# Cross attention in a fused Perceiver block: values of three or four key tiles together, projections and maxima thinned in the slots that hold values

## The diff under test

The values no longer follow in groups of two tiles at t = 2, 4, ..., 12 and one at t = 0, but in groups of three at t = 3, 6, 9 and of four at t = 0 (those of the batch before). That makes four groups for a batch where there were seven. The pT ring gets a fifth buffer, and the ring of key pairs goes from three to two. The uses of a batch are no longer spread evenly over 13 slots; slots with values get half the share of the others.

```diff
--- before.py
+++ after.py
@@ -98,7 +98,7 @@
     ctx, V, x1, ident = s["ctx"], s["V"], s["x1"], s["ident"]
     HG = 4
     PAIRS = H // 2
-    PTR, QR, K2R, LEAD = 4, 3, 3, 2
+    PTR, QR, K2R, LEAD = 5, 3, 2, 2
     cH = sb("cH", [P, 2, KT, 512], F32R)
     cL = sb("cL", [P, 2, KT, 512], F32R)
     kHL = [sb(f"kHL{i}", [P, HG, TK + 1], F32R) for i in range(2)]
@@ -129,7 +129,7 @@
     v1 = V[1].rearrange("p t h e -> p (t h e)")
     xnT = v1[:, 0:KT * TOK].rearrange("p (k t) -> p k t", k=KT)
     wq = v1[:, KT * TOK:KT * TOK + KT * 4 * P].rearrange("p (k g f) -> p k g f", k=KT, g=4)
-    qD = pT
+    qD = pT[:, 0:HG, :]
     onehotb = near.rearrange("p a k -> p (a k)")[0:PARTS * BUCKETS, 0:NEAR + TQ - 1]
     m16 = m8[0:B, :]
     stats = s["stats2"]
@@ -183,6 +183,15 @@
 
         return [x for n in range(len(wide)) for x in wide[n:n + 1] + narrow[2 * n:2 * n + 2]]
 
+    def is_slot(g):
+        return 0 <= g < NKT * B
+
+    def values_in(g):
+
+        t = g % NKT
+        tiles = range(g - 4, g) if t == 0 else range(g - 3, g) if t in (3, 6, 9) else ()
+        return [n for n in tiles if is_slot(n)]
+
 
     MASK = [("mask", 0)]
     TURN = [[("turn", 2 * k + half) for k in range(KT)] for half in range(2)]
@@ -198,8 +207,11 @@
     for j in range(1, B):
         listed = list(uses_of(j))
         whole, done = sum(share for _, share in listed), 0.0
+        first = NKT * (j - 1) - LEAD
+        room = [1.0 if values_in(g) else 2.0 for g in range(first, first + NKT)]
+        upto = [sum(room[:n + 1]) / sum(room) for n in range(NKT)]
         for use, share in listed:
-            slots[NKT * (j - 1) - LEAD + int(NKT * done / whole)].append(use)
+            slots[first + next(n for n in range(NKT) if done / whole < upto[n])].append(use)
             done += share
     for b in range(B):
         slots[NKT * (b + 1) + 2].insert(0, (b, 0, "D", 0))
@@ -233,14 +245,6 @@
 
     def batch_tile(g):
         return g // NKT, g % NKT
-
-    def is_slot(g):
-        return 0 <= g < NKT * B
-
-    def values_in(g):
-
-        t = g % NKT
-        return [n for n in ((g - 1,) if t == 0 else (g - 2, g - 1) if t % 2 == 0 else ()) if is_slot(n)]
 
     def k2_unit(g):
```

## The computation

```python
# x: (16, 64, 256), ctx: (16, 1601, 256), mask: (16, 1, 1, 1601)
q = (layernorm(x) @ Wq.T).reshape(B, 64, 16, 16)
k = (ctx @ Wk.T).reshape(B, 1601, 16, 16)
v = (ctx @ Wv.T).reshape(B, 1601, 16, 16)
scores = einsum("bqhd,bkhd->bhqk", q, k) + bias       # relative position, per head
attn = softmax(where(mask, scores, -1e9), axis=-1)
out = einsum("bhqk,bkhd->bqhd", attn, v).reshape(B, 64, 256)
x = x + out @ Wo.T
...
```

## The kernel as it stood

| | |
|---|---|
| median of 3 runs | 1430.47 us (1429.4 to 1431.6) |
| the profiled execution | 1431.22 us, span 1429.4 us |
| busy over the span | PE 93%, DVE 65%, ACT 59%, POOL 44% |
| matmuls of values (L405) | x6656, 114.7 us busy |
| exponentials (L458) | x416, mean 775 ns |
| key copies (k<-kHL) | x192, 128.0 KB each, 2.4 us from issue to landing |
| granted TensorE clock, 150 to 750 us | 1.00 |

### One profiled run, no edit

One profiled execution on the slowest core, in us unless ns is written; L12 is line 12 of the kernel. 1 busy time (PEld: TensorE's weight loads), 2 busy tenths in 40 slices (PEclk: granted clock), 3 DMA queues, 4 the chain that ended last, 5 costly groups with the idle time before them and its releaser, 6 DMA issues. The chain is left out here.

```text
span 1429.4 us, 35940 instructions
## 1 busy us (share of the span) xinstructions
PE 1329.5 (93%) x14426; PEld 1129.9 (79%) x14426; DVE 934.2 (65%) x2482; ACT 848.6 (59%) x1562; POOL 634.6 (44%) x502
## 2 busy tenths in 40 slices
PE   6889999999999999999999957758899999999997
PEld 5578988898889888888988846647677777777775
DVE  7466677667666776676677335417966676667776
ACT  4357767767677677677776736655634444444432
POOL 2624333434343434433342024322257776777764
PEclk9989999999999999999999968779999999999998
DMA  4413223323323332333231260000011101110000
GB/s 127 120 49 86 73 74 80 86 71 76 80 76 79 77 81 74 78 80 81 72 79 48 51 227 2 1 1 1 1 60 59 56 5 60 60 59 1 1 1 30
DMA packets 70293, 86.47 MB, mean 60 GB/s; under 512 B 18304, under 2 KB 56944, under 8 KB 68848
## 3 DMA queue, kind: packets, MB, share of 16 engines
q1 hardware_dynamic: 70128, 84.18, 21.1%
HBM read 54.78 MB, written 3.15 MB: 41 GB/s over the span
## 5 line engine op out<-in xcount | busy, mean ns | idle before, releaser
L458 ACT ACTIVATE pT<-ps,mcols 128x512 f32<-128x512 f32 (+1 forms) x416 | 309.1, 775 | 94.1 <-PE ps L391 56.6
L514 POOL TENSOR_TENSOR cL<-ctx,cH 128x512 fp32r<-128x512 f32 (+1 forms) x64 | 123.0, 1921 | 440.3 <-ACT cH L417 358.4
L470 DVE TENSOR_TENSOR kHL<-ps,kHL 64x512 fp32r<-64x512 f32 (+2 forms) x256 | 146.5, 572 | 191.1 <-ACT kHL L430 186.6
L477 DVE CUSTOM_DVE_ANT_0 ps<-ps,mneg 128x512 f32<-128x512 f32 (+1 forms) x384 | 232.0, 650 | 33.7 <-PE ps L354 31.4
L390 PE MATMUL ps<-qh,kHL 128*128 128x256 f32 (+1 forms) x832 | 218.9, 286 | 0.1
L391 PE MATMUL ps<-q,k 128*128 128x256 f32 (+1 forms) x832 | 214.5, 281 | 0.0
L1498 ACT ACTIVATE f_part<-late_ps,f_gate 128x256 f32<-128x256 f32 x256 | 107.3, 471 | 164.4 <-PE late_ps L1616 164.4
L354 PE MATMUL ps<-kHL,qh 128*128 128x512 f32 (+2 forms) x512 | 174.7, 374 | 8.7 <-issue 5.2
L1457 POOL TENSOR_TENSOR f_acc<-f_acc,f_part 128x512 f32<-128x512 f32 x128 | 165.2, 1291 | 33.5 <-ACT f_part L1498 33.5
L1515 DVE SCALAR_TENSOR_TENSOR f_vh<-late_ps,f_gate,f_vh 128x128 f32<-128x128 f32 x448 | 155.2, 346 | 7.6 <-PE late_ps L1588 0.2
L390 PEld LDWEIGHTS ps<-qh,kHL 128*128 128x128 f32 (+1 forms) x832 | 153.7, 185 | 8.1 <-ACT pT L458 1.5
(11 more groups left out here) (201 smaller groups left out, 2927.6 us busy)
## 6 DMA issues: line engine op xcount, KB each, us to landing
k<-kHL SPq DMA_DIRECT2D x192, 128.0 KB, 2.4
ctx<-in_ctxT SPq DMA_DIRECT2D x32, 512.0 KB, 4.6
vraw<-in_vw SPq DMA_DIRECT2D x8, 1024.0 KB, 5.0
oraw<-in_ow SPq DMA_DIRECT2D x8, 1024.0 KB, 7.1
ctx<-in_ctxT SPq DMA_DIRECT2D x16, 321.0 KB, 3.8
ctx<-in_ctxT SPq DMA_DIRECT2D x16, 256.0 KB, 4.1
m<-in_mask SPq DMA_DIRECT2D x16, 200.1 KB, 4.0
q_store<-pT SPq DMA_DIRECT2D x2, 1024.0 KB, 4.9
```

What stands on the lines that cost most here:

```text
L458: act.activation(pT[0:kw, g % PTR, c], psS[0:kw, u % 3, :], ACT.Exp, bias=s["mcols"][0:kw, 1, t, b:b + 1], scale=s["mcols"][0:kw, 0, t, b: ...
L470: v.tensor_tensor(kHL[par][other, 2 * i + g, k0:k0 + w], bank(n)[rows, 0:w], kHL[par][rows, 2 * i + g, k0:k0 + w].bitcast(F32), ALU.subtra ...
L477: v.tensor_tensor_reduce(bank(n)[:, 0:w], bank(n)[:, 0:w], bias, 1.0, -3e38, ALU.add, ALU.max, mx[:, par, i, c:c + 1]).then_inc(maxed, 1)
L514: pool.tensor_tensor(cL[:, x % 2, :, 0:w], ctx[:, x % 2, :, 0:w], cH[:, x % 2, :, 0:w].bitcast(F32), ALU.subtract)\
```

## Timing with the edit

The kernel now needs 4.3% more time.

| | before | changed |
|---|---|---|
| median | 1430.47 us, then 1429.93 us beside the changed kernel | 1490.59 us (1487.25 to 1492.37) |
| ratio to before | | 1.0428, 95% interval 1.0406 to 1.0449 |
| span of the profiled execution | 1429.4 us | 1489.9 us |
| PE / DVE / ACT busy | 93% / 65% / 59% | 89% / 63% / 57% |

The kernel became slower by about 61 us; 1421 us was forecast, with 1431 us as the upper end. Busy time hardly moved on any engine (TensorE 1329.5 us before, 1332.0 us after), so the whole loss is idle time of TensorE.

The account below looks back on a forecast made before the run. The prediction took TensorE's own sequence to bound cross attention: 1430.5 us, less 14.9 for crossings, plus 4.5 for key-ring seams and 1 for denser slots, gave 1421 us, range 1412 to 1431 us.

Parts of the forecast that it names:

- TensorE bounds cross attention: Cross attention: TensorE busy 197.94 of 200 us, ScalarE 143.79, VectorE 138.26, so only shortening TensorE's own sequence counts.
- A crossing costs 0.31 us, all on the path: Going in and out of a values group: three groups fewer in 16 batches save 48 x 0.31 = 14.9 us.
- The seam of the key ring: Between batches, tile 0's key copy waits for tile 11's scores: 0.3 us in each of 15 seams, 4.5 us added.
- the forecast's strongest case for slower: Key copies late by the full 1.2 us at 15 seams, 18 us, giving about 1434 us; chance of slower 0.12.
- Denser slots, at most 1 us: Slots without values load VectorE and its four banks more: no more than 1 us added, an estimate.

## Afterwards

### Why the prediction was wrong

The forecast was 1421 us: 14.9 us saved on 48 crossings between wide matmuls and groups of values, 4.5 us paid at the seams of the key ring and 1 us for denser slots.

**What happened.** The kernel took 1490.59 us for 1429.93 us because the narrow matmuls of values were taken from the places where they filled TensorE's waits. Before, a pair of tiles of values stood in the middle of every even slot, often between a matmul and a use that needs ScalarE's and VectorE's answer to it: between the last maxima and the shift, and between a chunk's projections and its first maxima. With the old kernel changed in this alone, the same pairs placed at the end of their slots and all other engines' programs untouched, it took 1467.46 us beside 1428.92 us, 39 us more. The regrouping with evenly dealt uses took 1472.87 us, 44 us more, and the two had the same waits: 11.6 us each in 600 us for the row maxima, and 22.7 and 22.9 us for maxima behind projections.

**TensorE bounds cross attention: right, but misread.** It was busy for 197.94 of 200 us, and that was taken to mean that only the length of its own sequence counts. Busy to 99% meant that this order hid nearly every latency, not that any order would. Afterwards it was busy for 186.08 of 200 us, and the whole kernel holds the same work. This is the step that failed: the sum had a term for work taken away and none for waits that this work had covered. The trace held them: the shift started 1.27 us after the last product for the maxima began, and the values' 1.09 us lay in between.

**What the loss is made of.** In the steady batches of the changed kernel, by distances between starts, a batch grew from 47.96 to 51.50 us, which is 57 us in 16 batches. Three crossings fewer took about 1.0 us off each; waits at single places, the bared latencies and the late key copies, put about 3.8 us on; and stops inside the groups of four tiles put on 0.8 us, some 12 us in all, whose cause is open.

**A crossing costs 0.31 us, all on the path: the size right, the "all" too strong.** A group of four in the changed kernel shows 0.31 us again; against even steps it is 0.33 us (0.09 into the group, 0.14 out of it, 0.10 at the step after). Three fewer in each batch are about 1.0 us, 16 us in 16 batches, so the forecast's 14.9 us were there; the bared waits outweighed them. Four crossings more in each batch of the old kernel, 64 in all, raised the time by only 0.53% (0.35% to 0.71%), 7.6 us and not 19.8, as a crossing also covers waits. The Trainium skill, "TensorEngine Tiling (Array Packing)", section "Key Properties", says that a change of tiling mode drains TensorE. The pauses of about 0.1 us at each end of a group of 17-column matmuls would fit that, but no run here shows that these matmuls are such a change or that it is the cause.

**The seam of the key ring: mechanism right for the changed kernel, too small, and the number luck for the ring alone.** The forecast took 0.3 us in each of 15 seams, 4.5 us, because issue and landing of the copy overlap in part. In the changed kernel, with slot 12 emptied of values, the first scores of tile 0 started 3.3 us after the issue of their copy began, where the forecast's wait allows 2.7; the profile puts 14 waits of 9.8 us in all down to the key copies, about double the term and half of the 18 us of the forecast's strongest case for slower, which named the wrong cause. Two pairs for three alone took 1432.97 us, 0.24% more (0.10% to 0.39%), 3.5 us. That this is near 4.5 us is luck: its three waits for copies, 4.1 us, all lie in the last batch, and the other seams had none.

**Denser slots, at most 1 us: wrong in sign with the old groups, wrong in size with the new.** The uneven lists alone, with the old pairs and rings, took 1417.46 us, a ratio of 0.9933 (0.9917 to 0.9949). In the changed kernel the same lists cost 18 us over the even ones (1490.59 against 1472.87 us). The two parts are not additive: which list is good depends on where the values stand. With the new groups the uneven lists take 1.15 us a batch off a wait for the second key projection in slot 12, but leave that slot so short that the key copies come late (the step into tile 0's scores is 0.79 us longer than even, for 0.12), bring a wait of 0.79 us in slot 2 in place of one of 0.54 us, and lengthen the stops inside the groups (0.80 us a batch for 0.42).

**How much one place was worth.** With the shift moved behind two projections of the next slot, the changed kernel took 1461.39 us: 29 us back, of which the 1.26 us in 15 batches explains 19. The late start of tile 0's scores (0.79 us a batch, mostly for the key copies) went with it, as the moved shift fills the slot ahead of it, and two shorter waits came new (0.53 and 0.42 us). Inside the groups of values the waits fell from 0.80 to 0.48 us a batch; why is not settled.

**What stays open.** Five pT buffers and three key pairs were not run together. That the ring is not behind the 44 us of the evenly dealt regrouping is read from its trace, where tile 0's scores start no later than before in all batches but the last. The parts of the other waits, 0.79 us a batch in slot 2 and 0.65 us in slot 4, are read from the trace and were not undone one by one.

### What to carry to other kernels

When TensorE is busy to 99%, ask of each block of work that is to be moved what it stands between: look up, on the timeline, when the next dependent matmul's inputs became ready, and count the block as cover. Fewer, longer groups save their entry price, here 0.3 us each where nothing waits, but leave the slots that they left without filler, here for waits of 0.65 to 1.56 us. Give each place where a matmul waits for another engine's answer a filler of its own before regrouping, and try the parts of such a change apart: one part here gained 0.7%, and together they lost 4.3%.

### What the hardware showed beside that

In six of the groups of four tiles, one in every second batch, TensorE stopped in the middle for 1.3 to 2.4 us, although the last exponentials that it needed ended about 0.4 us after the stop began. The rows of one such stop, and then the DMA queue of instructions from 346.5 to 350 us (packets, MB, share):

```profile
345.81 1.39 PE L409 MATMUL ps<-pT,V 128*17 128x64 f32 x82
349.42 0.52 PE L409 MATMUL ps<-pT,V 65*17 65x64 f32 x22 [2.22 <-issue]
```

```profile
q8 instruction: 1, 0.02, 2.1%
```

The last exponentials had ended at 347.35 us, and a transfer of the instruction queue starts at 346.75 us, just ahead of the stop; others start at 241.6 and 451.0 us, with stops from 241.8 to 244.3 and from 452.0 to 453.6 us. In all six cases such a transfer starts 0.2 to 1.1 us ahead of the stop, and the stop ends 2.4 to 2.7 us after it started. The kernel before has no such stop, although it runs the same number of instructions in groups of half the length. So a long run of very short matmuls may outrun the fetching of instructions here; no run tested it. With evenly dealt uses the stops are 0.7 to 0.8 us and end 0.2 to 0.3 us after the last exponentials, so those can as well be waits for ScalarE. The Trainium skill, "Runtime: NRT & Kernel Launch", section "Instruction fetch mechanics", says that instructions come in blocks of 16 KiB, 256 of them, by a DMA queue of the sequencer, and that the cost is mostly hidden; these stops of up to 2.4 us, if they are of that kind, are where it is not.
